# Folding the next head's weights in six stages inside the attention loop of a transformer layer

## What was changed

`head_dmas` is cut into `head_stage(h, stage)` with six stages. For head 0 all six are emitted together as before. For the other heads they are emitted inside the loop of the head before, each after the value product of one key tile: stage 0 (the Wqb transfer) at key tile 0; stages 1 to 3 (four multiplications each) at 3, 4 and 5, the last with the transfer of the key half of Wkvb; stage 4 (four multiplications and the transfer of the value half) at 7; stage 5 (the last four, and the rotary queries' transfer) at 9. The waits on c_bn, c_c1 and c_c2 stand at the first multiplication of each weight.

```diff
+        def head_stage(h, stage, first=False):
+            hb = h % 2
+            if stage == 0:
+                hw = list(gate_A) if first else [(c_whf, c_whf.n)]
+                E("sync", lambda e, h=h: e.dma_start(
+                    out=stage_w[:].rearrange("p (a c) -> p a c", c=128),
+                    in_=wqb[:, h * 192:h * 192 + 128].rearrange("(a p) c -> p a c", p=128)),
+                  waits=hw, inc=c_wh, inc_amt=16)
+            elif stage in (1, 2, 3):
+                for kb in range((stage - 1) * 4, stage * 4):
+                    fw = []
+                    if kb == 0:
+                        fw = [(c_wh, c_wh.n), (c_bn, c_bn.n)]
+                    E("scalar", lambda e, kb=kb, hb=hb: e.mul(
+                        out=wqbn_h[hb][:, kb * 128:(kb + 1) * 128],
+                        in_=stage_w[:, kb * 128:(kb + 1) * 128], mul=qlnw[:, kb:kb + 1]),
+                      waits=fw, inc=(c_whf if kb == 11 else None))
+                if stage == 3:
+                    E("sync", lambda e, h=h: e.dma_start(
+                        out=stage_w[:, 0:512].rearrange("p (a c) -> p a c", c=128),
+                        in_=wkvb[:, h * 256:h * 256 + 128].rearrange("(a p) c -> p a c", p=128)),
+                      waits=[(c_whf, c_whf.n)], inc=c_wh, inc_amt=16)
+            elif stage == 4:
...
+            elif stage == 5:
...
         def head_dmas(h, first=False):
...
+            for st in range(6):
+                head_stage(h, st, first=first)
...
         for h in range(NH):
             hb = h % 2
-            if h + 1 < NH:
-                head_dmas(h + 1)
+            stage_at = {0: 0, 3: 1, 4: 2, 5: 3, 7: 4, 9: 5}
...
                 av_abs.append(c_av.n)
+                if h + 1 < NH and kt in stage_at:
+                    head_stage(h + 1, stage_at[kt])
                 for qt in range(kt, NT):
```

More of the change, by code:

```diff
@@ L596, in _emit_seq @@
                   (c_wpef, c_wpef.n), (c_qpew[0], c_qpew[0].n), (c_qpew[1], c_qpew[1].n), (c_tkpe_ev, c_tkpe_ev.n)]
-        def head_dmas(h, first=False):
[L599 to L634, removed]
@@ new lines, in head_stage @@
+        def head_stage(h, stage, first=False):
[21 more added lines that the diff above has]
+            elif stage == 4:
+                for kb in range(4):
+                    fw = []
+                    if kb == 0:
+                        fw = [(c_wh, c_wh.n), (c_c1, c_c1.n)]
+                    E("scalar", lambda e, kb=kb, hb=hb: e.mul(
+                        out=wkvbk_h[hb][:, kb * 128:(kb + 1) * 128],
+                        in_=stage_w[:, kb * 128:(kb + 1) * 128], mul=kvlnw[:, kb:kb + 1]),
+                      waits=fw, inc=(c_whf if kb == 3 else None))
+                E("sync", lambda e, h=h: e.dma_start(
+                    out=stage_w[:, 0:512].rearrange("p (a c) -> p a c", c=128),
+                    in_=wkvb[:, h * 256 + 128:h * 256 + 256].rearrange("(a p) c -> p a c", p=128)),
+                  waits=[(c_whf, c_whf.n)], inc=c_wh, inc_amt=16)
+            elif stage == 5:
+                for kb in range(4):
+                    fw = []
+                    if kb == 0:
+                        fw = [(c_wh, c_wh.n), (c_c2, c_c2.n)]
+                    E("scalar", lambda e, kb=kb, hb=hb: e.mul(
+                        out=wkvbv_h[hb][:, kb * 128:(kb + 1) * 128],
+                        in_=stage_w[:, kb * 128:(kb + 1) * 128], mul=kvlnw[:, kb:kb + 1]),
+                      waits=fw, inc=(c_whf if kb == 3 else None))
+                E("sync", lambda e, h=h, hb=hb: e.dma_start(
+                    out=qpe_sl[hb][:].rearrange("p (a j) -> p a j", j=DR),
+                    in_=qpe_s[:, h * DR:(h + 1) * DR].rearrange("(a p) j -> p a j", p=128)),
+                  waits=[(c_qpew[0], c_qpew[0].n), (c_qpew[1], c_qpew[1].n),
+                         (c_tq, c_tq.n)], inc=c_qpeh, inc_amt=16)
```

## The program it belongs to

```python
x = x + attn(layernorm(x))     # 16 heads, low-rank q and kv, causal softmax, out-projection
x = x + ffn(layernorm(x))      # einsum('btd,rde->bte') over 8 factors / sqrt(8) + bias

# attn
q  = rmsnorm(h @ Wqa, q_a_ln_w) @ Wqb          # per head: 128 "nope" + 64 rotary columns
kv = rmsnorm(compressed_kv, kv_a_ln_w) @ Wkvb  # per head: 128 key + 128 value columns
attn = softmax(causal(query @ key^T * scale))
out = (attn @ v) @ Wo
```

## The kernel as it stood

| | |
|---|---|
| runs | 6577.46 and 6845.59 us, median 6711.53 |
| profiled execution | 6577.62 us, span 6576.1 us |
| PE busy | 3971.9 us (60%) |
| ACT busy | 1917.2 us (29%) |
| DVE busy | 1098.2 us (17%) |
| mean granted TensorE clock, by core | 0.747 to 0.752 |

### Its profile

How to read it: one execution, slowest core, us unless ns; L and a number is a source line. 1 busy time by engine, 2 the same in 40 slices (tenths; PEclk the granted TensorE clock), 3 DMA queues, 4 the chain that set the end, 5 groups by cost and what they waited for, 6 DMA issues and landing times.

```text
span 6576.1 us, 67494 instructions; the slowest of 8 cores (6544.9 to 6576.1 us)
## 1 busy us (share of the span) xinstructions
PE 3971.9 (60%) x23520; PEld 1852.8 (28%) x23520; DVE 1098.2 (17%) x1945; ACT 1917.2 (29%) x3481; POOL 201.3 (3%) x284
## 2 busy tenths in 40 slices
PE   3664656564656563976646655565665656649666
PEld 1332322232323231432213322232322323224222
DVE  1221311111111110100012223111111111101000
ACT  1332133333333431530013320333333343325100
POOL 1000000000000000000010000000000000000000
PEclk9776867676767776987767777776777777779888
DMA  4001246666675004452240013100000000064422
GB/s 93 32 33 18 48 86 138 138 138 138 135 143 108 22 17 122 153 179 96 96 107 33 33 18 45 28 15 26 19 22 25 16 26 19 12 177 147 151 97 97
DMA packets 299615, 500.56 MB, mean 76 GB/s; under 512 B 141345, under 2 KB 227617, under 8 KB 262433
## 3 DMA queue, kind: packets, MB, share of 16 engines
q0 software_dynamic: 86400, 191.38, 16.2%
q1 hardware_dynamic: 189090, 220.57, 10.8%
q10 hardware_dynamic: 23808, 84.29, 3.3%
HBM read 418.59 MB, written 117.44 MB: 82 GB/s over the span
## 4 chain that ended last, share of the span: by engine, by line
PE 54%; ACT 15%; DMA 12%; issue 9%; DVE 5%; another core or an unknown queue 3%; ACTq 1%; SPq 1%; DVEq 0%; POOL 0%; POOLq 0%
PE psA L919 6%; PE psA L385 6%; PE psA L645 6%; DMA stage_w_u<-wkvb 4%; PE psB L1243 4%; PE psA L1243 4%; DMA ln2T_u<-ln2t_s 4%; PE psA L1118 3%; PE psB L1118 3%; PE psB L882 3%; PE psB L887 3%; ACT ptpool L899 3%; PE psA L511 3%; PE psB L385 2%
## 5 line engine op out<-in xcount | busy, mean ns | idle before, releaser
L899 ACT ACTIVATE ptpool<-psB 128x512 bf16<-128x512 f32 (+3 forms) x1280 | 630.1, 532 | 745.1 <-PE psB L887 736.2
L882 PE MATMUL psB<-QnT_u,KnT_u 128*128 128x512 bf16 (+3 forms) x1280 | 505.2, 405 | 344.7 <-ACT ptpool L899 344.5
L919 PE MATMUL psA<-ptpool,Vh_u 128*128 128x512 bf16 (+3 forms) x1280 | 451.0, 398 | 282.3 <-DVE ptpool L906 220.5
L887 PE MATMUL psB<-QpeTa_u,kpeT_aug 66*128 66x512 bf16 (+3 forms) x1280 | 527.0, 412 | 111.2 <-DMA QpeTa_u<-sb_st 111.2
L385 PE MATMUL psA<-wa_bf,ln1T_u 128*128 128x512 bf16 x1536 | 474.4, 423 | 60.8 <-DVE ln1T_u L358 47.3
L645 PE MATMUL psA<-qa_nT,wqbnh_u 128*128 128x512 bf16 x1536 | 388.9, 420 | 37.1 <-ACT wkvbvh_u L626 37.1
L906 DVE TENSOR_TENSOR ptpool<-ptpool,maskT 128x128 bf16<-128x128 bf16 x512 | 115.1, 225 | 1762.9 <-ACT ptpool L899 1762.9
L1243 PE MATMUL psA<-f_bf_u,ln2T_u 128*128 128x512 bf16 x1024 | 265.6, 427 | 145.6 <-DMA ln2T_u<-ln2t_s 130.8
L1243 PE MATMUL psB<-f_bf_u,ln2T_u 128*128 128x512 bf16 x1024 | 258.9, 420 | 149.7 <-DMA ln2T_u<-ln2t_s 149.7
L1118 PE MATMUL psA<-wo_bf_u,OT_wo_u 128*128 128x512 bf16 x1024 | 229.4, 386 | 181.7 <-DMA wo_bf_u<-wo 169.9
L919 PEld LDWEIGHTS psA<-ptpool,Vh_u 128*128 128x128 bf16 x1280 | 130.6, 102 | 682.6 <-issue 666.9
(11 more groups left out here) (161 smaller groups left out, 4634.5 us busy)
## 6 DMA issues: line engine op xcount, KB each, us to landing
acc_f<-fac POOLq DMA_DIRECT2D x128, 1024.0 KB, 8.4
xs_u<-x SPq DMA_DIRECT2D x32, 1024.0 KB, 4.9
xre_u<-x SPq DMA_DIRECT2D x32, 1024.0 KB, 6.6
r_s<-r1sb_u ACTq DMA_DIRECT2D x32, 1024.0 KB, 3.9
r1f_u<-r_s SPq DMA_DIRECT2D x32, 1024.0 KB, 7.0
out<-outsb_u SPq DMA_DIRECT2D x32, 1024.0 KB, 4.8
stage_w_u<-wqb SPq DMA_DIRECT2D x32, 768.0 KB, 5.0
stage_w_u<-wkvb SPq DMA_DIRECT2D x64, 256.0 KB, 3.1
```

The costliest lines, as they stand in the source:

```text
L882: E("tensor", lambda e, hb=hb, kt=kt, q0=q0, wd=wd, boff=boff: e.matmul(out=psB[:, boff:boff + wd], lhsT=KnT[hb][:, kt * 128:(kt + 1) * 12 ...
L887: E("tensor", lambda e, hb=hb, kt=kt, q0=q0, wd=wd, boff=boff: e.matmul(out=psB[:, boff:boff + wd], lhsT=kpeT_aug[:, kt * 128:(kt + 1) * 128],
L899: E("scalar", lambda e, q0=q0, wd=wd, boff=boff, pto=pto: e.activation(out=ptpool[:, pto + q0:pto + q0 + wd], in_=psB[:, boff:boff + wd], ...
L919: E("tensor", lambda e, hb=hb, kt=kt, q0=q0, wd=wd, pto=pto: e.matmul(out=psA[:, q0:q0 + wd], lhsT=Vh[hb][:, kt * 128:(kt + 1) * 128], rhs ...
```

## Forecast, written ahead of the run

The prediction took each head's attention start to be bound by ScalarE's order of work, folds and transfer waits preceding the first exponential. Its sum, -340 + 37 + 30 = -273 us from 6,577.6, gave about 6,304; it predicted 6,300 us, range 6,210 to 6,420.

## Measured

Run time went down by 4.3%.

| | before | after |
|---|---|---|
| profiled execution | 6577.62 us | 6293.10 us |
| its span (slowest core) | 6576.1 us (core 5) | 6291.5 us (core 6) |
| mean granted clock of that core | 0.749 | 0.760 |
| all runs: median (lowest to highest) | 6717.95 (6576.31 to 6993.78), 10 runs | 6464.27 (6288.10 to 6574.48), 11 runs |
| ratio, 95% interval | | 0.9568 (0.9535 to 0.9602) |

The change makes the kernel 4.3% faster. The medians hold runs in which the cores of a die had a lower granted clock than usual; the ratio rests on the others.

A forecast was written before the change was run, and what follows sets the result against it.

The forecast's parts named there:

- the base of the sum: Whole kernel: the forecast's starting time, the profiled execution's 6,577.6 us, to which -273 us was added.
- TensorE's wait for the first exponentials, to go: 340 us: Start of each head's attention: of TensorE's 344.5 us standing still over 30 heads, 340 us was taken as removed.
- A fifth of the folds' 186 us, to show in the loops: 37 us: Attention loops: folds moved there mostly fit ScalarE's idle time; 37 us of their 186 us over 30 heads would show.
- Folds that still wait beside the transfers of the factors: Heads beside the factor transfers: a fold may still wait at its new place; 30 us allowed in all.
- The strongest rival: Attention loop: fold gaps drop TensorE's clock 0.87 to 0.50, 444 us more, about 6,750 us; slower by over 2%: 0.03.

## Looking back

### Why the prediction was right, and where it was wrong

**The main cause.** Before the change, ScalarE could not start a head's exponentials until it had folded the next head's weights, and in the middle of those folds it waited twice for a transfer into the one staging tile. TensorE stood still for it: 344.5 us in 30 heads. The change sends each transfer two or more key tiles before its folds and puts the folds where ScalarE is idle. With that wait at 0 the profiled time went from 6577.62 to 6293.10 us, 0.9568 of before by the timed runs (0.9535 to 0.9602).

**Waits, not work.** Most of the stall was the two waits for transfers. The kernel before, with staging tiles of its own for the two Wkvb halves and so without these waits, but with all 20 folds still ahead of the loop, took 6287.64 us, the change's own time; TensorE's wait was 65.2 us there. The time from first scores to first exponential, 391.8 us in all heads on core 5, was 100.8 us there and is 22.7 in the change. The work's share lies mainly in the second sequence, where that kernel still has 69.0 us and the change 11.1. Moving the block as it stands is worth nothing: with all folds and transfers put together behind the first key tile, the wait was 359.0 us, and the profiled time 6748.57 us.

**The order of work as such.** In the trace of before, the first complete scores of head 0 begin at 841.96 us and take 0.58 us, and their exponential starts at 853.35 us, right behind the last fold. In between ScalarE idles 3.15 and 3.38 us for the two Wkvb transfers, and doesn't take the exponential first. The Trainium skill, "TensorE: Matmul & The Clock Gate", section "Architectural detail: the array is 16× 32×32, not 1× 128×128", says that ScalarE's queue is strictly first in, first out. The trace agrees: the exponential came 11.4 us after its scores began, through those two idle times.

**The forecast: 6,300 us, range 6,210 to 6,420.** The median of all eleven runs, 6464.27 us, lies above the range. The step that failed is the base of the sum: it began at the 6,577.6 us of one execution of before, while the median of all its ten runs is 6717.95 us, 140 us more, and seven of the ten took 6670 us or longer. Of the two runs that were known, 6577.46 and 6845.59 us, the sum followed the lower one, and the range left no room for the other. From 6717.95 us the same sum gives about 6,445, 19 us below the measured median. The mechanism held, and the difference that was forecast, 273 us, was 284.5 between the profiled executions and 253.7 between the medians. The profiled execution, 6293.10 us, lies 7 us from the forecast, and part of that is luck, since errors in the terms cancel:

- *TensorE's wait for the first exponentials, to go: 340 us.* Right. It went from 344.5 us to nothing. The stretch from first scores to first exponential fell by 212.7 + 156.4 = 369.1 us on core 5, which is more, since that stretch also holds the time in which TensorE fills the other banks.
- *A fifth of the folds' 186 us, to show in the loops: 37 us.* Too much. Where no factor transfers run, the loops took 645.7 us before and 639.5 after on core 5, with some 6 us more of ScalarE's work in each, but at a higher granted clock. Between loops of equal clock the folds show with 0.1 to 0.2 us: the medians over the second sequence's loops on all cores are 41.4 us before and 41.6 after at 0.87, and 44.0 and 44.1 at 0.77. ScalarE idled 1.04 to 1.14 us ahead of exponentials that no lot precedes, and a lot of four folds lasts 1.28 us.
- *Folds that still wait beside the transfers of the factors, which GpSimd's queue reads during the first sequence: 30 us.* Too little, and the mechanism was right: on core 5 ScalarE waited 54.3 us in those loops for the Wkvb halves, the loops grew by 49.9 us and the start of the heads by 13.2 us; on core 6 the loops grew by 72.0. Each Wkvb transfer was issued only two key tiles ahead of its folds. With the Wkvb transfers issued at the first key tile, into tiles of their own, these loops took 624.0 instead of 693.4 us on core 5. With the term before, the two wrong sizes nearly cancel.
- *The strongest rival: gaps left by the folds let TensorE's granted clock fall from 0.87 to 0.50, for 444 us more.* It came only in small part, and only where ScalarE also waits for transfers. In the loops of the first sequence, where ScalarE waits for Wkvb, the mean granted clock of the eight cores lay between 0.798 and 0.825 before and between 0.768 and 0.787 after. In the second sequence, with the same folds and no such wait, it lay between 0.801 and 0.821 before and between 0.822 and 0.849 after. On core 5 TensorE's busy time in the first sequence's loops, for the same matmuls, went from 501.1 to 518.4 us; these 17 us are an estimate of what the lower clock cost there.

**The mean clock is no cause either.** On core 5 it rose from 0.749 to 0.762. The stretches from first scores to first exponential that went away had stood at 0.50, the lower level, in all 30 heads. Taking core 5's gain of 299.8 us at 0.50 out of 6576.1 us at 0.749 leaves (6576.1 x 0.749 - 299.8 x 0.50) / 6276.3 = 0.761: nearly all of the rise is what removing the stall makes by itself, and the two movements in the loops nearly cancel.

**Why the first sequence gained less.** GpSimd's queue reads the factors until 2,085 us before and 2,077 after (the last issue on core 5). Its heads are shorter now, so one more of them falls in that time: the thirteenth began at 2,156 us before and at 2,033 after. The Wkvb halves, and the small transfer of the softmax statistics that the first scores need (QpeTa), take longer there. The Trainium skill, "DMA: Bandwidth & Descriptors", section "Issuing engines are not separate DMA queues", says that transfers of all issuing engines run on the same 16 DMA engines and interleave. The trace agrees: on core 6 after the change, a transfer of the key half of Wkvb lands after 5.5 us in the median while the factors are read (8.8 at most) and after 2.9 us otherwise; one of the value half after 7.7 us (9.3 at most) and 3.1 us.

What is open: how the gain would split if only the twelve Wqb folds had been left ahead of the loop; that was not tried. Nor is it shown how much of the growth of the first sequence's loops is the waits and how much the lower clock that came with them.

### What to carry to other kernels

Look at what stands ahead of the first instruction of a stage on an engine that runs in order: a wait for a transfer there costs the whole stage, even if the engine is only 29% busy over the kernel. Take the wait away first, by issuing the transfer early into a buffer of its own; here that alone was worth as much over the whole kernel as moving all the work (6287.64 and 6293.10 us). The two add up only in part: both together reached 6201.9 us in the fastest of five runs. When work is spread into a loop, put its transfer far enough ahead for the slowest landing in the trace (9.3 us), not for the usual one (3.0 us). And start a forecast of the time from what all known runs say, not from the fastest of them.

### What the runs showed that had not been expected

- The same 6.2 us of folds cost 4 us a head in the second sequence and less in the first: with the waits gone but all folds still ahead of the loop, the first exponential came (on core 5) 4.7 us after the first scores in most heads of the second sequence (0.7 with the change), but 0.7 to 3.7 us in heads 1 to 13 of the first sequence, since the QpeTa transfer, issued just ahead of the folds, landed later there.
- A fold of 128x128 is listed with 387 ns, yet four follow each other in 1.28 us and twelve in 3.61 us, about 0.3 us each: consecutive ones overlap, so a listed duration times the count overstates such a lot.
